# The norm ahead of the last attention in five groups of batches, with token sums on partitions, and one constant load less

## The chip, the cores and the metric

The kernel runs on one core of one Trainium2 chip. The time is the device time of one launch in microseconds (us). Before the change the median of three runs was 1228.99 us (1223.38 to 1231.45).

## The reference

Four layers are applied one after the other to x (16 batches, 128 tokens, 256 features), each added to x: an attention over features with a mask, a GRU over the tokens, a coupled oscillator (four derivative stages per token), and an attention over tokens. The change touches the root-mean-square norm at the head of the fourth:

```python
def _rms_norm(x, g):
    y = xf * jax.lax.rsqrt(jnp.mean(xf * xf, axis=-1, keepdims=True) + EPS)
    return y.astype(x.dtype) * g
scale, shift = jnp.split(emb @ W_emb + b_emb, 2, axis=-1)
xn = _rms_norm(x, g_norm) * (1.0 + scale) + shift
qkv = xn @ W_qkv
# q, k: _rms_norm per head of 16 features; softmax(q k^T / 4) v; then o + o @ W_out
return x + that
```

## The kernel before, in words

Each engine has its own instruction stream, written out by hand with semaphores; there is no planner. SP's queue issues all loads in one order (L364 to L387). The first three loads after the first attention's weights count on the semaphore `later_loaded` (b0, identity16, identity), and so does `select_sb` (L379), a constant of 16 blocks of one-hot rows, issued after the chunks of x and the mask rows. VectorE's first instructions (L1085 to L1089, which make `k_const`) wait for 16 x 4 on `later_loaded`; ScalarE waits for `k_const` before anything else; TensorE waits for the four loads ahead of its slot 12.

The first attention runs in units of four heads of a batch. GpSimd multiplies the keys' rows by the mask (L937) and adds the outputs to `SEQ` (L964); it waits for the load of `SEQ` at unit 2 and for all weights at unit 8 (L995). Then come the input products of the GRU, and a loop over 128 tokens that carries GRU and oscillator together; here TensorE, VectorE and ScalarE hand each step to one another. GpSimd adds each token's results into `SEQ` (L1028), which holds x as [feature within 128, token, half of the features, batch]: neighbouring tokens of one batch lie 32 floats apart.

After the loop the norm runs for all batches at once. ScalarE squares `SEQ` in four pieces of 32 tokens (L853) into `sq3`, which lies in `mask_rows`. TensorE multiplies each block of 8 tokens x 16 batches with a column of 1/256 (L613), which puts sums with (token, batch) on partitions, 16 columns in all. VectorE adds eps (L1321), GpSimd raises to -1/2 (L1061), TensorE transposes (L617), ScalarE copies (L855), and TensorE spreads each row of 128 values to all partitions with `select_sb` (L620, one product for 8 tokens). VectorE multiplies `SEQ` with these (L1325) into `xg`, which lies in `cand_all` in the order token, half, batch. One wait on `xg_ready` then opens the attention.

The last attention is a loop over slots i from -13 to 67, with batch b and group g = divmod(i, 4). Every engine goes through the slots in order. TensorE projects queries and keys of batch b+3 in slots g = 0 and 1 (L631), values in g = 3 (L640); it transposes normed head rows (L650), makes scores (L661), transposes probabilities (L669), multiplies with values (L682), and adds x and the output projection (L696, L698). ScalarE norms batch b+4 in slots g = 3 (L861, two instructions of 128 elements that read one batch of `xg` at a stride of 32 floats), squares the projection (L867), makes high parts and exponentials (L888). VectorE takes maxima, sums the head squares (L1330), scales heads (L1343), subtracts for the low parts (key lows: L1356). GpSimd raises head means to -1/2 (L1066) and copies x back per batch (L1070). So slot -13 holds the norm of batch 0, slots -12 and -11 its projection, slot -10 its head sums, and slot -2 the first scores.

Of the kernel before, what the change touches and what calls it, by code (L numbers as in the profile page):

```python
# [33 lines left out]

L3_SLOTS = range(-13, UNITS + 4)
# [32 lines left out]
def cond_resid_kernel(nc, x_cbn, x_seq, cond_rows, cond_t, wq_t, wk_t, wv_t, b0, w_ih, w_hh, b_ih, b_hh, b_hn,  # L68
                      coupling_t, bias_t, w_emb, b_emb, g_norm, w_qkv, g_q, g_k, w_out, identity_in, identity16_in, row_consts_in, stack_in, select_in, out):
    ctx = ExitStack()  # L70
    with ctx:
# [23 lines left out]
        select_sb = sb("select_sb", [T // 8, T // 8, 128])  # L95
# [73 lines left out]
        mean_eps = sb("mean_eps", [128, T // 8])  # L169
        rstd3 = sb("rstd3", [128, T // 8])  # L170
        rstd_rows = sb("rstd_rows", [T // 8, 128])

        x1_bias = mask_rows[:].rearrange("p b n -> p (b n)")
        sq3 = x1_bias.rearrange("p (k t b) -> p k t b", k=KC, b=B)
        xg = cand_all[:].rearrange("p (t k b) -> p t k b", k=KC, b=B)
# [89 lines left out]
        rstd_rows_ready = sem("rstd_rows_ready")  # L265
        rstd_broadcast_ready = sem("rstd_broadcast_ready")
        rstd_transposed = sem("rstd_transposed")
# [93 lines left out]
        with nc.Block() as block:  # L361
            @block.sync
            def _(sp):
# [15 lines left out]
                sp.dma_start(select_sb[:], select_in).then_inc(later_loaded, 16)  # L379
# [18 lines left out]
            def _(pe):  # L398
# [210 lines left out]
                for g in range(T // 8):  # L609
                    if g % 4 == 0:  # L610
                        pe.wait_ge(squares_ready, g // 4 + 1)
                    for k in range(KC):
                        i = mm(bank[0][:, g:g + 1], sq3[:, k, 8 * g:8 * g + 8].rearrange("p t b -> p (t b)"), mean_ones[:, 0:1], start=(g == 0 and k == 0), stop=(k == KC - 1), skip_group_check=True)  # L613
                i.then_inc(mean_square_ready, 1)

                pe.wait_ge(rstd_ready, 1)
                nc.tensor.transpose(bank[1][0:T // 8, 0:128], rstd3[:], identity[:]).then_inc(rstd_transposed, 1)  # L617
                pe.wait_ge(rstd_rows_ready, 1)
                for g in range(T // 8):
                    i = mm(bank[2 + g // 4][:, (g % 4) * 128:(g % 4) * 128 + 128], select_sb[:, g], rstd_rows[:], start=(g % 4 == 0), stop=True, skip_group_check=True)  # L620
                    if g % 4 == 3:
                        i.then_inc(rstd_broadcast_ready, 1)
                pe.wait_ge(xg_ready, 1)
# [99 lines left out]
            def _(act):  # L723
# [130 lines left out]
                act.wait_ge(rstd_transposed, 1)  # L854
                nc.scalar.activation(rstd_rows[:], bank[1][0:T // 8, 0:128], ACT.Copy).then_inc(rstd_rows_ready, 1)  # L855

                def l3_norm(b):
                    act.wait_ge(xg_ready, 1)
                    at_least(act, v3_projected, b - 1)
                    for k in range(KC):  # L860
                        i = nc.scalar.activation(xn[:, b % 2, k], xg[:, :, k, b], ACT.Identity, scale=gain_shift[:, k, b:b + 1], bias=gain_shift[:, 2 + k, b:b + 1])  # L861
# [59 lines left out]
            def _(pool):  # L921
# [138 lines left out]
                pool.wait_ge(mean_eps_ready, 1)  # L1060
# [411 lines left out]
```

## Time and profile before

| | |
|---|---|
| median of three runs | 1228.99 us |
| profiled execution | 1230.97 us, span 1229.2 us |
| TensorE, VectorE, ScalarE, GpSimd busy | 84%, 81%, 63%, 37% |
| first attention, from ScalarE's first work to the last add | 20.93 to 317 us |
| recurrence ends (last oscillator state) | about 990.5 us |
| last attention to the end | 1017 to 1229 us |
| mean granted TensorE clock | 0.719 (0.50 is the lower level, 1.00 the higher) |

The time contains the span from the first to the last instruction and about 2 us around it. The rows come from the one profiled execution. In them PE is TensorE, PEld its weight loads, DVE VectorE, ACT ScalarE, POOL GpSimd, SPq the queue that issues DMAs. An fp32 product of TensorE is recorded as two instructions.

### The profile page before, as it was taken

How to read it: one execution, taken by the hardware profiler on the slowest of the kernel's cores; microseconds unless marked ns; L12 is line 12 of the kernel's file. 1: busy time of each engine (PE TensorE's matmuls, PEld its weight loads, DVE VectorE, ACT ScalarE, POOL GpSimd, SP SyncE). 2: the span in 40 equal slices, each digit the busy share in tenths (PEclk: the TensorE clock that was granted, in tenths of full speed). 3: DMA queues.
4: the chain of work that ended last, by engine and by line, in shares of the span. 5: the costliest groups of instructions: out<-in, count | busy, mean ns of one | idle time of the engine just before them, and what ended most of it. 6: DMA issues, size and time to landing. Idle time of an engine off the chain costs nothing.

```text
span 1229.2 us, 58190 instructions
## 1 busy us (share of the span) xinstructions
PE 1037.2 (84%) x20273; PEld 802.2 (65%) x20273; DVE 993.4 (81%) x5919; ACT 778.7 (63%) x4134; POOL 456.1 (37%) x1232
## 2 busy tenths in 40 slices
PE   2998888887997888888888888888888877999997
PEld 0444444443447777777777777777777775888885
DVE  0768788787238999999999999999999924988884
ACT  1568788787235666666666666666666624888874
POOL 2446666655502223223222222232232215545540
PEclk9999999999795555555555555555555557999998
DMA  8100000000000000000000000000000000000000
GB/s 318 28 2 1 2 2 2 2 2 2 1 0 3 0 0 0 0 0 0 0 0 0 0 0 0 0 0 0 0 0 0 1 1 1 11 11 15 14 12 17
DMA packets 10871, 13.72 MB, mean 11 GB/s; under 512 B 6036, under 2 KB 8728, under 8 KB 10648
## 3 DMA queue, kind: packets, MB, share of 16 engines
q1 hardware_dynamic: 10792, 12.67, 2.9%
q8 instruction: 49, 0.80, 0.3%
q14 instruction: 30, 0.25, 0.1%
HBM read 10.57 MB, written 2.10 MB: 10 GB/s over the span
## 4 chain that ended last, share of the span: by engine, by line
DVE 43%; PE 32%; ACT 12%; issue 9%; POOL 1%; DMA 1%; SPq 1%; DVEq 0%; ACTq 0%; POOLq 0%
DVE bank L1163 16%; PE bank L451 6%; DVE stage_base L1163 6%; DVE tanh_lo L1194 5%; DVE cubic L1163 4%; DVE q_state L1163 4%; PE bank L518 4%; PE bank L430 3%; ACT bank L808 3%; DVE negmax L1107 3%; ACT probs_t L743 3%; PE bank L661 3%; PE bank L669 2%; PE bank L682 2%; PE bank L631 2%
## 5 line engine op out<-in xcount | busy, mean ns | idle before, releaser
L535 PE MATMUL bank<-tanh_hi,coupling_parts 128*128 128x16 f16 x6144 | 249.8, 176 | 97.4 <-ACT tanh_hi L807 80.7
L535 PEld LDWEIGHTS bank<-tanh_hi,coupling_parts 128*128 128x128 bf16 x6144 | 203.5, 105 | 136.1 <-ACT tanh_hi L807 118.2
L807 ACT ACTIVATE tanh_hi<-bank 128x32 f16<-128x32 f32 x512 | 101.2, 198 | 232.4 <-DVE bank L1163 232.4
L1107 DVE TENSOR_REDUCE negmax<-bank 128x2 f32<-128x512 f32 x256 | 170.5, 688 | 66.2 <-PE bank L430 65.4
L549 PE MATMUL bank<-h_split,w_hh_parts 128*128 128x16 f16 x4608 | 205.6, 175 | 2.4 <-DVE h_split L1190 2.3
L549 PEld LDWEIGHTS bank<-h_split,w_hh_parts 128*128 128x128 bf16 x4608 | 177.6, 105 | 4.3 <-DVE h_split L1190 2.7
L1035 POOL TENSOR_TENSOR p_pairs<-p_terms 128x32 f32<-128x32 f32 x127 | 32.1, 252 | 389.7 <-ACT p_terms L819 389.7
L743 ACT ACTIVATE probs_t<-bank 128x512 f32<-128x512 f32 x256 | 149.1, 601 | 19.6 <-PE bank L435 18.7
L551 PE MATMUL bank<-h_split,w_hh 128*128 128x16 f16 x1536 | 154.1, 174 | 0.0
L541 PE MATMUL bank<-tanh_lo,coupling 128*128 128x16 f16 x2048 | 130.7, 174 | 0.2
L809 ACT ACTIVATE q_squared<-bank 128x32 f32<-128x32 f32 x512 | 116.6, 228 | 0.0
L1194 DVE TENSOR_TENSOR tanh_lo<-bank,tanh_hi 128x32 f16<-128x32 f32 x512 | 97.6, 191 | 3.8 <-ACT bank L808 0.3
L551 PEld LDWEIGHTS bank<-h_split,w_hh 128*128 128x128 f16 x1536 | 100.3, 104 | 0.0
L1163 DVE SCALAR_TENSOR_TENSOR bank<-bank,stage_base 128x32 f32<-128x32 f32 x512 | 99.4, 194 | 0.2
L1163 DVE SCALAR_TENSOR_TENSOR stage_base<-cubic,bank 128x32 f32<-128x32 f32 x512 | 95.6, 187 | 4.5
L808 ACT ACTIVATE bank<-bank 128x32 f32<-128x32 f32 x512 | 98.4, 192 | 0.0
L1163 DVE SCALAR_TENSOR_TENSOR bank<-p_state,drive_scaled 128x32 f32<-128x32 f32 x512 | 97.9, 191 | 0.0
L435 PE MATMUL bank<-q_max_rows,k_rows 32*128 32x256 f16 x512 | 96.9, 288 | 1.1 <-ACT probs_t L743 1.1
L541 PEld LDWEIGHTS bank<-tanh_lo,coupling 128*128 128x128 f16 x2048 | 94.3, 104 | 3.0 <-DVE tanh_lo L1194 0.2
L1066 POOL TENSOR_TENSOR qk_rstd<-qk_mean,minus_half 128x32 f32<-128x32 f32 x16 | 86.8, 5428 | 24.8 <-DVE qk_mean L1332 24.8
L430 PE MATMUL bank<-k_rows,qk_rows 32*128 32x256 f16 x512 | 92.6, 292 | 3.3 <-DVE negmax L1107 2.8
L1163 DVE SCALAR_TENSOR_TENSOR q_state<-bank,stage_base 128x32 f32<-128x32 f32 x512 | 91.5, 179 | 0.2 <-issue 0.2
(168 smaller groups left out, 2799.5 us busy)
## 6 DMA issues: line engine op xcount, KB each, us to landing
mask_rows<-in_cond_rows_dram SPq DMA_DIRECT2D x4, 512.0 KB, 7.7
SEQ<-in_x_seq_dram SPq DMA_DIRECT2D x1, 2048.0 KB, 14.8
out_dram<-v_batch SPq DMA_DIRECT2D x16, 128.0 KB, 1.7
cand_all<-in_x_cbn_dram SPq DMA_DIRECT2D x3, 512.0 KB, 7.8
w_hh_sb<-in_w_hh_dram SPq DMA_DIRECT2D x1, 768.0 KB
w_ih_sb<-in_w_ih_dram SPq DMA_DIRECT2D x1, 768.0 KB
w_qkv_sb<-in_w_qkv_dram SPq DMA_DIRECT2D x1, 768.0 KB
cand_all<-in_x_cbn_dram SPq DMA_DIRECT2D x2, 256.0 KB, 4.2
```

Source lines behind the costliest of these rows:

```text
L430: return mm(bank[i % 3][:, qc * N:(qc + 1) * N], qk_rows[rows, u % 4, 0, qc * 128:(qc + 1) * 128], k_rows[rows, u % 6], start=(qc == 0), s ...
L535: mm(bank[s % 2][:, m * B:(m + 1) * B], coupling_parts[:, part, k, m * 128:(m + 1) * 128], tanh_hi[:, s % 2, k * B:(k + 1) * B], start=(pa ...
L541: i = mm(bank[s % 2][:, m * B:(m + 1) * B], coupling_16[:, k, m * 128:(m + 1) * 128], tanh_lo[:, s % 2, k * B:(k + 1) * B], start=False, s ...
L549: mm(dst, w_hh_parts[:, part, k, columns], h_split[:, k, 0], start=(first and k == 0 and part == 0), stop=False, skip_group_check=True)
L551: i = mm(dst, w_hh_16[:, k, columns], h_split[:, k, 1], start=False, stop=(k == KC - 1), skip_group_check=True)
L743: nc.scalar.activation(probs0_t[:, i % 8].rearrange("p c q -> p (c q)"), bank[3 + i % 2][:], ACT.Exp).then_inc(probs0_t_ready, 1)
L807: activation(tanh_hi[:, s % 2], q_psum(s), ACT.Tanh).then_inc(tanh_hi_ready, 1)
L808: activation(tanh_full[:, s % 2], q_psum(s), ACT.Tanh).then_inc(tanh_full_ready, 1)
L809: activation(q_squared[:, s % 2], q_psum(s), ACT.Square).then_inc(q_squared_ready, 1)
L1107: nc.vector.tensor_reduce(negmax0[:, u % 2, :, j], bank[i % 3][:].rearrange("p (c k) -> p c k", c=KC), AXIS_X, ALU.max, negate=True).then_ ...
L1163: stt = lambda o, i0, sc, i1, op0=ALU.mult, op1=ALU.add: V.scalar_tensor_tensor(out=o, in0=i0, scalar=sc, in1=i1, op0=op0, op1=op1)
L1194: V.tensor_tensor(tanh_lo[:, s % 2], tanh_full[:, s % 2], tanh_hi[:, s % 2], ALU.subtract).then_inc(tanh_lo_ready, 1)
```

## The change

The norm goes by groups of 2, 4, 4, 4 and 2 batches, each with its own squares, sums, eps, power, spread and scaling. The sums have the tokens of one batch on partitions: one column per batch, from `sq3` in the order half, batch, token. The spread needs no transpose, no copy and no `select_sb`: a column of `rstd3`, broadcast over 128 columns, times the identity gives one batch's row on all partitions. So the load of `select_sb` is gone, and the waits on `later_loaded` ask for three loads. `xg` lies in the order half, batch, token. The first two groups' sums and eps stand ahead of the slots; the rest are put into slots -13, -10, -6 and -4 of TensorE and VectorE, and into the batch loop of GpSimd. ScalarE squares all five groups ahead of its slots, after the last add into `SEQ`.

```diff
+X3_GROUPS = ((0, 2), (2, 6), (6, 10), (10, 14), (14, 16))
+MEAN_BANK = (7, 6, 7, 6, 7)
+RSTD_BANK = (4, 5, 2, 6, 7)
...
-        select_sb = sb("select_sb", [T // 8, T // 8, 128])
...
-        sq3 = x1_bias.rearrange("p (k t b) -> p k t b", k=KC, b=B)
-        xg = cand_all[:].rearrange("p (t k b) -> p t k b", k=KC, b=B)
+        sq3 = x1_bias.rearrange("p (k b t) -> p k b t", k=KC, b=B)
+        xg = cand_all[:].rearrange("p (k b t) -> p k b t", k=KC, b=B)
... SP
-                sp.dma_start(select_sb[:], select_in).then_inc(later_loaded, 16)
... TensorE (and the same wait of VectorE)
-                        pe.wait_ge(later_loaded, 16 * 4)
+                        pe.wait_ge(later_loaded, 16 * 3)
...
-                for g in range(T // 8):
-                    if g % 4 == 0:
-                        pe.wait_ge(squares_ready, g // 4 + 1)
-                    for k in range(KC):
-                        i = mm(bank[0][:, g:g + 1], sq3[:, k, 8 * g:8 * g + 8].rearrange("p t b -> p (t b)"), mean_ones[:, 0:1], ...)
...
-                for g in range(T // 8):
-                    i = mm(bank[2 + g // 4][:, (g % 4) * 128:(g % 4) * 128 + 128], select_sb[:, g], rstd_rows[:], ...)
...
-                pe.wait_ge(xg_ready, 1)
+                def x3_mean_squares(c):
+                    pe.wait_ge(squares_ready, c + 1)
+                    at_least(pe, mean_eps_ready, c - 1)
+                    for b in range(*X3_GROUPS[c]):
+                        for k in range(KC):
+                            i = mm(bank[MEAN_BANK[c]][:, b:b + 1], sq3[:, k, b], mean_ones[:, 0:1], ...)
+                    i.then_inc(mean_square_ready, 1)
+                def x3_rstd_rows(c):
+                    pe.wait_ge(rstd_ready, c + 1)
+                    first = X3_GROUPS[c][0]
+                    for b in range(*X3_GROUPS[c]):
+                        i = mm(bank[RSTD_BANK[c]][:, (b - first) * T:(b - first + 1) * T], rstd3[:, b:b + 1].broadcast_to([128, 128]), identity[:], ...)
+                    i.then_inc(rstd_broadcast_ready, 1)
+                x3_mean_squares(0)
+                x3_mean_squares(1)
... TensorE, first in each slot i
+                    if i in (-13, -10):
+                        x3_rstd_rows((-13, -10).index(i))
+                    if i == -10:
+                        x3_mean_squares(2)
+                    if i == -6:
+                        x3_mean_squares(3)
+                        x3_mean_squares(4)
+                    if i == -4:
+                        x3_rstd_rows(2)
+                        x3_rstd_rows(3)
+                        x3_rstd_rows(4)
+                    if i == -2:
+                        pe.wait_ge(xg_ready, 2)
+                    if i == 0:
+                        pe.wait_ge(xg_ready, len(X3_GROUPS))
... ScalarE
-                for c in range(4):
-                    act.wait_ge(x3_ready, T + 1 if c == 3 else T)
-                    nc.scalar.activation(sq3[:, :, 32 * c:32 * c + 32].rearrange("p k t b -> p t k b"), seq[:, 1 + 32 * c:33 + 32 * c], ACT.Square).then_inc(squares_ready, 1)
+                act.wait_ge(x3_ready, T + 1)
+                for first, last in X3_GROUPS:
+                    nc.scalar.activation(sq3[:, :, first:last], seq[:, 1:, :, first:last].rearrange("p t k b -> p k b t"), ACT.Square).then_inc(squares_ready, 1)
... ScalarE, l3_norm(b)
-                    act.wait_ge(xg_ready, 1)
+                    act.wait_ge(xg_ready, [first <= b < last for first, last in X3_GROUPS].index(True) + 1)
-                        i = nc.scalar.activation(xn[:, b % 2, k], xg[:, :, k, b], ...)
+                        i = nc.scalar.activation(xn[:, b % 2, k], xg[:, k, b], ...)
... GpSimd: x3_rstd(0), x3_rstd(1) ahead of its loop, then in it
+                def x3_rstd(c):
+                    pool.wait_ge(mean_eps_ready, c + 1)
+                    columns = slice(*X3_GROUPS[c])
+                    nc.gpsimd.tensor_tensor(rstd3[:, columns], mean_eps[:, columns], minus_half[:, columns], ALU.pow).then_inc(rstd_ready, 1)
...
                 for b in range(-3, B):
+                    if b == -2:
+                        x3_rstd(2)
+                        x3_rstd(3)
+                        x3_rstd(4)
... VectorE
+                def x3_mean_eps(c):
+                    dve.wait_ge(mean_square_ready, c + 1)
+                    nc.vector.tensor_scalar(mean_eps[:, columns], bank[MEAN_BANK[c]][:, columns], EPS, None, ALU.add).then_inc(mean_eps_ready, 1)
+                def x3_scale(c):
+                    dve.wait_ge(rstd_broadcast_ready, c + 1)
+                    first, last = X3_GROUPS[c]
+                    for k in range(KC):
+                        i = nc.vector.tensor_tensor(xg[:, k, first:last], seq[:, 1:, k, first:last].rearrange("p t b -> p b t"), bank[RSTD_BANK[c]][:, 0:(last - first) * T].rearrange("p (b t) -> p b t", t=T), ALU.mult)
+                    i.then_inc(xg_ready, 1)
+                x3_mean_eps(0)
+                x3_mean_eps(1)
... VectorE, first in each slot i
+                    if i in (-13, -10):
+                        x3_scale((-13, -10).index(i))
+                    if i == -10:
+                        x3_mean_eps(2)
+                    if i == -6:
+                        x3_mean_eps(3)
+                        x3_mean_eps(4)
+                    if i == -4:
+                        x3_scale(2)
+                        x3_scale(3)
+                        x3_scale(4)
```

## Rows read from the trace of the kernel before

**Rows 1.** The chain of waits, first 70 us: start us, us, what.

```profile
4.49 0.43 SPq L372
...
9.55 10.48 DMA select_sb<-in_select_in_dram
...
20.93 1.28 ACT L732
```

**Rows 2.** Timeline, start: start us, us, engine, line, operation, shapes, [idle before, releaser].

```profile
20.13 0.16 DVE L1085 CAST b_high<-b_sb 128x1 f16<-128x1 f32 x1 [20.13 <-DMA select_sb<-in_select_in_dram]
...
27.75 0.67 POOL L937 TENSOR_TENSOR k_rows<-qk_rows,mask_rows 128x256 f16<-128x256 f16 x1 [2.18 <-ACT qk_rows L739]
...
52.84 0.80 POOL L964 TENSOR_TENSOR SEQ<-SEQ,y_sb 128x64 f32<-128x64 f32 x1
...
87.19 0.21 POOL L995 TENSOR_TENSOR gate_bias<-b_ih_sb,b_hh_sb 128x4 f32<-128x4 f32 x1
```

**Rows 3.** DMA issues, KB, us to landing; among them the line of L373.

```profile
SEQ<-in_x_seq_dram SPq DMA_DIRECT2D x1, 2048.0 KB, 14.8
...
identity<-in_identity_in_dram SPq DMA_DIRECT2D x1, 64.0 KB, 2.1
...
L373 SPq DMA_DIRECT2D mask_rows<-in_cond_rows_dram x1: 432/432/432, 5.0 to 5.0; - x1
...
DMA to landing us min/median/max: 5.3/5.3/5.3
```

**Rows 4.** Busy time by stretch: stretch, us, engines' busy us, PEclk, DMA share, GB/s.

```profile
60.00:70.00 10.00, 9.58 (x63) 3.73 (x63) 5.78 (x12) 6.22 (x14) 2.95 (x9) 1.00 0.01 3
```

**Rows 5.** The chain of waits, 990 to 1037 us.

```profile
990.76 13.82 PE bank L613 x64
...
1004.86 2.95 POOL rstd L1061
...
1008.59 7.21 PE bank L620 x32
...
1015.82 1.29 DVE cand_all L1325 x2
...
1017.14 1.10 ACT xn L861 x2
...
1018.38 3.76 PE bank L631 x8
...
1022.16 0.61 ACT qk_sq L867
...
1023.84 5.44 POOL qk_rstd L1066
...
1031.42 5.44 POOL qk_rstd L1066
```

**Rows 6.** Lines by shape, 984 us on: count, busy us, mean ns, idle before.

```profile
L1066 POOL TENSOR_TENSOR qk_rstd<-qk_mean,minus_half 128x32 f32<-128x32 f32 x16 | 86.8, 5428 | 24.8 <-DVE qk_mean L1332 24.8
...
L888 ACT ACTIVATE probs_t<-bank,negmax 128x128 f32<-128x128 f32 x256 | 73.4, 384 | 0.0
...
L861 ACT ACTIVATE xn<-cand_all,gain_shift 128x128 f32<-128x128 f32 x32 | 17.9, 623 | 8.6 <-DVE cand_all L1325 8.6
...
L1325 DVE TENSOR_TENSOR cand_all<-SEQ,bank 128x512 f32<-128x512 f32 x8 | 5.1, 684 | 7.2 <-PE bank L620 7.2
...
L853 ACT ACTIVATE mask_rows<-SEQ 128x1024 f32<-128x1024 f32 x4 | 3.9, 1065 | 0.0
```

**Rows 7.** Timeline: last add into SEQ, and the first scores.

```profile
990.78 0.25 POOL L1028 TENSOR_TENSOR SEQ<-SEQ,q_clipped 128x32 f32<-128x32 f32 x1 [4.53 <-DVE q_clipped L1318]
...
1036.94 0.61 PE L661 MATMUL bank<-qk_rows,k_rows 32*128 32x128 f16 x8
```

**Rows 8.** Busy time by stretch, of the ramp and the steady part.

```profile
1018.40:1023.30 4.90, 4.83 (x12) 3.55 (x12) 0.50 (x1) 1.14 (x3) 0.00 (x0) 0.58 0.01 3
...
1063.40:1185.90 122.50, 122.50 (x1536) 103.55 (x1533) 106.74 (x196) 103.51 (x293) 63.82 (x23) 1.00 0.04 13
```

More of the change, by code:

```diff
@@ L606, in _ @@
                 pe.wait_ge(q_clipped_ready, T + 1)
-                for g in range(T // 8):
-                    if g % 4 == 0:
-                        pe.wait_ge(squares_ready, g // 4 + 1)
-                    for k in range(KC):
[L613 to L618, printed above, removed]
-                for g in range(T // 8):
-                    i = mm(bank[2 + g // 4][:, (g % 4) * 128:(g % 4) * 128 + 128], select_sb[:, g], rstd_rows[:], start=(g % 4 == 0), stop=True, skip_group_check=True)
-                    if g % 4 == 3:
-                        i.then_inc(rstd_broadcast_ready, 1)
-                pe.wait_ge(xg_ready, 1)
+                def x3_mean_squares(c):
[3 more added lines that the diff above has]
+                        for k in range(KC):
+                            i = mm(bank[MEAN_BANK[c]][:, b:b + 1], sq3[:, k, b], mean_ones[:, 0:1], start=(b == X3_GROUPS[c][0] and k == 0), stop=(k == KC - 1), skip_group_check=True)
+                    i.then_inc(mean_square_ready, 1)
[3 more added lines that the diff above has]
+                    for b in range(*X3_GROUPS[c]):
+                        i = mm(bank[RSTD_BANK[c]][:, (b - first) * T:(b - first + 1) * T], rstd3[:, b:b + 1].broadcast_to([128, 128]), identity[:], start=(b == first), stop=True, skip_group_check=True)
+                    i.then_inc(rstd_broadcast_ready, 1)
+                x3_mean_squares(0)
+                x3_mean_squares(1)
                 def l3_project(w, b):
@@ L1082, in _ @@
                 dve.wait_ge(first_loaded, 16 * FIRST_LOADS)
-                dve.wait_ge(later_loaded, 16 * 4)
+                dve.wait_ge(later_loaded, 16 * 3)
                 nc.vector.tensor_copy(b0_high[:], b0_sb[:]).then_inc(b0_high_ready, 1)
@@ L1318, in _ @@
                 V.tensor_scalar(q_clipped[:, 0], q_state[:, 0], CLAMP, -CLAMP, ALU.min, ALU.max).then_inc(q_clipped_ready, 1)
-                dve.wait_ge(mean_square_ready, 1)
-                nc.vector.tensor_scalar(mean_eps[:], bank[0][:, 0:T // 8], EPS, None, ALU.add).then_inc(mean_eps_ready, 1)
-                for c in range(4):
+                def x3_mean_eps(c):
+                    dve.wait_ge(mean_square_ready, c + 1)
+                    columns = slice(*X3_GROUPS[c])
+                    nc.vector.tensor_scalar(mean_eps[:, columns], bank[MEAN_BANK[c]][:, columns], EPS, None, ALU.add).then_inc(mean_eps_ready, 1)
+                def x3_scale(c):
                     dve.wait_ge(rstd_broadcast_ready, c + 1)
+                    first, last = X3_GROUPS[c]
                     for k in range(KC):
-                        i = nc.vector.tensor_tensor(xg[:, 32 * c:32 * c + 32, k], seq[:, 1 + 32 * c:33 + 32 * c, k], bank[2 + c][:].rearrange("p (t b) -> p t b", b=B), ALU.mult)
-                i.then_inc(xg_ready, 1)
+                        i = nc.vector.tensor_tensor(xg[:, k, first:last], seq[:, 1:, k, first:last].rearrange("p t b -> p b t"), bank[RSTD_BANK[c]][:, 0:(last - first) * T].rearrange("p (b t) -> p b t", t=T), ALU.mult)
+                    i.then_inc(xg_ready, 1)
+                x3_mean_eps(0)
+                x3_mean_eps(1)
                 def l3_head_means(b):
@@ L1460 @@
         "w_out": by_feature(v["L3_cond_W_out"]),
-        "identity_in": np.eye(128, dtype=np.float32), "identity16_in": np.eye(128, dtype=np.float16), "row_consts_in": rows, "stack_in": stack_selection(), "select_in": np.repeat(np.eye(T // 8, dtype=np.float32)[:, :, None], 128, axis=2),
+        "identity_in": np.eye(128, dtype=np.float32), "identity16_in": np.eye(128, dtype=np.float16), "row_consts_in": rows, "stack_in": stack_selection(),
     }
```

17 lines of the change are left out of this document (6 added, 11 removed).

## The prediction

> **What bounds the kernel now.** I read first where the span begins, since the diff also drops a load. The chain of waits opens with issues on SP's queue and then one 10.48 us piece, the load of select_sb; ScalarE's first work, its table load, starts at 20.93 [rows 1]. The timeline says why: VectorE's first instruction, L1085, sat idle 20.13 us, released by that load [rows 2]. In the code VectorE waits there for four loads on later_loaded (b0, identity16, identity, select_sb), and ScalarE waits for k_const, which VectorE makes next. So nothing of the first attention but one key projection runs before 20 us, for a tile that is not read before 1008 us [rows 5].
>
> Second, the stretch between the recurrence and the last attention. In the chain of waits [rows 5] one engine after the other holds it: 32 mean-square products (64 records, since an fp32 product is recorded twice) 13.82 us, the power on GpSimd 2.95, 16 broadcast products 7.21, the last scaling on VectorE 1.29, and only then, at 1017.14, the first norm on ScalarE. That is 26.4 us after 990.76 in which the attention has not begun. Then comes a ramp: projection, head norms of batch 0 and 1 on GpSimd (5.44 us each), until scores start at 1036.94 [rows 7].
>
> Third, the steady part: in 1063.4 to 1185.9 TensorE is busy the whole time at full clock [rows 8]. The change takes no TensorE work out of it, so whatever the ramp gains early reaches the end only if the ramp ends early; what ScalarE gains there (the norm now reads contiguous data) is hidden under TensorE.
>
> **The start.** Without select_sb, later_loaded is complete with the identity load, issued at 4.49 [rows 1] and 2.1 us in flight [rows 3]: 6.6. VectorE's three small steps took 20.13 to 20.93, ScalarE's start, so ScalarE starts near 7.5 instead of 20.93: **13.4 us earlier**. What is late next? GpSimd's L937 reads the first mask at 27.75 [rows 2], 14.4 after the shift. That load is issued at 5.0 and lands 5.3 later [rows 3], which leaves 4 us for its scaling on VectorE. The first addition into SEQ (L964) moves from 52.84 to 39.4 [rows 2]; the load of SEQ, issued half a us behind select_sb's 9.55 [rows 1], lands 14.8 later [rows 3], by 24.9. The weights are wanted at 87.19 (L995), then 73.8 [rows 2]; the DMA share from 60 to 70 us is 0.01 [rows 4]. No gate moves in, and the later issues each go out one select_sb issue sooner. From there to the end of the recurrence all is compute with unchanged code, so I carry 13.4 through; bounds 10 (contention with loads in flight) and 13.5.
>
> **The squares.** They now wait for the last add into SEQ, which ends at 991.03 [rows 7], so t0 = 991.1. Before, the first three of four waited for one add less. ScalarE does five in order, 4096 elements, and its norm of batch 0 stands behind all five. Contiguous, by L853, 4 x 1.065 = 4.3 us [rows 6]. But the new view steps through tokens, 128 bytes apart. The nearest row is L861, which reads its input in just that way: 623 ns for 128 elements, against 384 for L888 of the same size reading PSUM contiguously [rows 6]. The difference of 239 ns is 1.9 ns an element at most, as L861 also has a scale operand more. I take two thirds, 1.2 ns: 4.3 + 4.9 = 9.2 us, ends at 1000.3; bounds 995.4 (no penalty) and 1003.1 (1.9).
>
> The Trainium skill, "SBUF — State Buffer", section "Door 1: The DMA port swizzle", speaks against the change here: "consecutive accesses to the same 16-byte line hit full bandwidth", and each new line pays. The L861 row agrees in direction; the page has no price for ScalarE, so the sum goes by the row.
>
> **The first group.** Squares of group 0 (512 elements) end at 992.25, of group 1 at 994.55. Mean squares cost 13.82 / 16 = 0.86 us a batch at the half clock [rows 5]: group 0 992.3 to 994.0, group 1 994.6 to 998.05. The power costs by the column: 2.95 us for 16 [rows 5], 5.43 for 32 [rows 6], so 0.155 a column and 0.47 fixed; group 0 takes 0.8, hidden under the products of group 1. On TensorE the rows of group 0 stand behind those products: 2 x 0.45 (7.21 / 16) to 998.95. VectorE scales 2 x 256 elements, by L1325 (684 ns for 512 [rows 6]) 0.4 each plus 1.2 ns an element for the strided SEQ operand, 0.7 each: 1000.4. So norm(0) starts at **1000.5 instead of 1017.14, 16.6 earlier**; with no stride penalty 998.65 (18.5 earlier), with 1.9 ns 1003.1 (14.0). It reads contiguous data now, 0.3 us less for its pair.
>
> **What the interleaved groups give back.** P is the end of the first projection, before 1018.38 + 3.76 = 1022.1 [rows 5]; from it I compare.
> Slot -10: VectorE's scaling of group 1 and mean_eps(2) stand ahead of l3_head_means(0). TensorE makes 4 rows (0.9 at full clock), VectorE scales 2 x 1.3 us, and adds eps once mean squares of group 2 are there. head_means starts at P + 3.9, before at P + 0.7 (after the square of 0.61 [rows 5]): **+3.2**; bounds 2.4 (no penalty) and 4.8 (half clock, where four batches of mean squares take 3.5 us).
> GpSimd: three powers of 4, 4 and 2 columns (1.1 + 1.1 + 0.8) come between the head norms of batch 0 and 1. Between these stood 1031.42 - 1029.28 = 2.1 us idle [rows 5]; the first fits, the others wait for mean_eps(3) behind VectorE's head scaling: **+1.3**, bounds 0.9 and 2.9.
> Slot -4: scaling of groups 2 to 4 on VectorE, 2 x (1.3 + 1.3 + 0.7) = 6.6 us, stands ahead of l3_value_lows(1), l3_key_lows(0) and l3_head_scale(1), and the scores wait for the key lows. GpSimd's 5.43 us for batch 1 covers about half: **+3.4**; bounds 1.0 (contiguous: 3.5 us, nearly all covered) and 6.
> TensorE's part of this, mean squares of groups 2 to 4 and 14 rows, fills gaps while GpSimd works; at half clock it is late by about 2 us more, inside these bounds.
> Clock: granted 0.58 in 1018.4 to 1023.3 and 1.00 in the steady part [rows 8]; the new products lie in what was idle before, so I count nothing either way, and ±2 in the range.
>
> **The sum.** -13.4 - 16.6 - 0.3 + 3.2 + 1.3 + 3.4 = -22.4 us. The profiled execution took 1230.97 (span 1229.2), 2 us above the median of 1228.99; from the median 1206.6, and as the price of stride is my weakest number and more of its range lies on the cheap side of the ramp, I say **1206**. All cheap: -13.4 - 18.8 + 4.3, with 2 for the clock, 1199. All dear: -13.4 - 14.3 + 13.7, 1215.
>
> **Rivals.**
> *Only the start gains* (0.09): the three give-backs eat the ramp, as VectorE is late once per slot and the ramp is a chain of dependent steps. For: the all-dear sum leaves 0.6 us. Against: rows 6 put 26 us of serial work at stake. Time 1228.99 - 13.4 = 1215.6, right at the bound of 1%.
> *Only the ramp gains* (0.07): another load or the fetch of the first instructions holds the first attention at about 20 us, e.g. the last mask or x chunk behind the full queues. Against: the landings in rows 3 and the code's order of use. Time 1229 - 9 = 1220.
> *Slower* (0.03), one mechanism: the stride. 4096 elements on ScalarE and 4096 on VectorE are read 128 bytes apart on or near the path. To end 1% slower, 34.7 us more than my sum is needed, 4.2 ns more an element, 5.4 in all above contiguous. L861's whole duration is 623 / 128 = 4.9 ns an element, fixed part included, so ScalarE at least is excluded by it; VectorE has no such row before. Time 1241 or more. It is the skill's rule on 16-byte lines (named above) at a price several times what ScalarE's row bears out.
> *Better than all cheap* (0.03): the full clock held through the ramp, 1195.
>
> **Numbers.** The forecast has 0.78. Range 1198 to 1216: from below the all-cheap sum to the start alone. Faster by over 1% (under 1216.7; 1% is about what a measurement of this kernel tells from none): 0.78 + 0.03 and most of the first rival, 0.87. Within 1%: the second rival and the rest, 0.10. Slower 0.03.
>
> **What would show it.** VectorE's L1085 starting near 6.7 and released by the identity load, ScalarE's first work near 7.5, and the recurrence ending 13 us earlier. Mean squares in three places; squares of group 1 taking 2.3 us (1.1: the stride is free); the first norm 9.4 us after the last add into SEQ, before 26.1. Scores starting about 37 us after that add, before 45.9 (41 if the ramp gained only half). TensorE busy throughout the steady part for as long as before. It is wrong if VectorE's first instruction is released by a later load, if the scalings of groups 2 to 4 hold the key lows by over 6 us, or if the steady part changes length.

## The result, and the profile after

The changed kernel took 1217.9 us median of four runs (1208.61 to 1223.23) against 1229.01 of before beside it: ratio 0.9883 [0.9837, 0.993]. It is faster by 11 us by the medians (their quotient is 0.991) and by 14 by the ratio, against the 22.4 us of the prediction's sum. Run again later (E1 below) it took 1217.38 against 1227.65: 0.9927 [0.9889, 0.9965], 9 to 10 us faster. A ratio is taken from the fast runs alone, a median from all runs of its series, so the two can differ by some us. The profiled execution took 1223.23, the slowest of its four, with a span of 1221.1 us, and is read below for where work stands rather than for its end.

**The start moved as forecast.** Timeline of the changed kernel, its first instructions and the first add into `SEQ`:

```profile
6.67 0.16 DVE L1108 CAST b_high<-b_sb 128x1 f16<-128x1 f32 x1 [6.67 <-DMA identity<-in_identity_in_dram]
7.46 1.28 ACT L749 ACT_TABLE_LOAD   x1 [7.46 <-DVE k_const L1112]
...
39.42 0.80 POOL L979 TENSOR_TENSOR SEQ<-SEQ,y_sb 128x64 f32<-128x64 f32 x1
```

VectorE's first instruction is now released by the load of `identity`. ScalarE starts at 7.46 in place of 20.93 [rows 1], and the first add stands at 39.42 in place of 52.84 [rows 2]: 13.4 us each. (The last add into `SEQ`, at the other end of the recurrence, came only 2.1 us earlier than before, 988.69 against 990.78.)

**Five us later TensorE stops.** Its timeline in the unit after that add; the last bracket of a row is the idle time before it and what ended it:

```profile
43.04 1.07 PE L449 MATMUL bank<-probs_t,v_batch 128*32 128x256 f32 x16 [0.15 <-issue]
...
44.16 0.27 PE L428 MATMUL bank<-k_rows,qk_rows 32*128 32x256 f16 x1
49.73 0.39 PE L433 MATMUL bank<-q_max_rows,k_rows 32*128 32x256 f16 x1 [5.30 <-issue]
49.92 0.42 PE L422 MATMUL bank<-qk_parts,stack_sb 32*128 32x256 f16 x1
```

The 5.30 us lie inside one slot, between two products with no wait of the program between them, and "issue" means that no semaphore ended them. What arrives just then is in the DMA view of 46 to 50 us (40 slices of 0.1 us, then queues with packets, MB and share of 16 engines):

```profile
GB/s 16 26 27 31 31 21 19 22 23 27 26 12 12 13 18 177 6 6 6 6 6 6 6 6 8 8 7 6 7 7 6 6 7 7 6 7 7 6 7 7
...
q1 hardware_dynamic: 792, 0.05, 11.4%
q8 instruction: 1, 0.02, 1.5%
```

One packet of 16 KB from an instruction queue is transferred from 47.5 us on, and TensorE goes on 2.2 us later. Around it 792 packets of data carry only 0.05 MB: they are the gains of queries and keys (L385 here), loaded in 64-byte pieces. In the trace of before such a packet comes at 46.5 us as well, but there TensorE, 13.4 us later with all its work, comes to this place only at about 57.8 (44.4 + 13.4). If it is the same packet, a fetch that was on time by some 11 us became late by 3, and cost 5.3. That reads as if the packet kept its time while TensorE came earlier; the kernels without pieces below show that it does not.

**Behind the stop the clock is low.** Busy time by stretch in the changed kernel (us; PE, PEld, DVE, ACT, POOL; then PEclk, DMA share, GB/s):

```profile
38.00:44.00 6.00, 5.52 (x60) 2.51 (x59) 5.54 (x12) 3.80 (x8) 3.43 (x9) 1.00 0.08 9
44.00:48.00 4.00, 0.43 (x7) 0.11 (x3) 0.69 (x1) 0.38 (x1) 0.35 (x1) 0.94 0.17 20
...
60.00:70.00 10.00, 9.95 (x76) 4.50 (x75) 5.47 (x12) 5.72 (x12) 4.47 (x13) 0.50 0.00 0
```

TensorE had just reached the full level (the 16 output products took 1.07 us at 43.04, 1.93 before that), stood still, and was granted 0.50 from 47.5 us to 75. At unit 6 the add into `SEQ` is 8.3 us ahead of before (78.57 against 86.89), not 13.4. From there to the last add of the first attention the profile of before took 230.0 us and this one 235.5; but the eleven other traces without a stop in that stretch, all with the same work there, range from 228.6 to 235.8, so these 5.5 us are no effect of the change that one profile could show.

**The ramp.** Timeline of the changed kernel from the last add into `SEQ` to the first scores:

```profile
988.69 0.25 POOL L1043 TENSOR_TENSOR SEQ<-SEQ,q_clipped 128x32 f32<-128x32 f32 x1 [4.53 <-DVE q_clipped L1341]
988.97 7.55 ACT L870 ACTIVATE mask_rows<-SEQ 128x512 f32<-128x512 f32 x5 [1.42 <-POOL SEQ L1043]
...
997.70 0.88 ACT L876 ACTIVATE xn<-cand_all,gain_shift 128x128 f32<-128x128 f32 x2 [1.17 <-DVE cand_all L1352]
...
1005.74 0.69 DVE L1360 TENSOR_REDUCE qk_sum<-qk_sq 128x32 f32<-128x512 f32 x1
...
1010.93 5.12 PE L613 MATMUL bank<-mean_ones,mask_rows 128*128 128x1 f32 x24
...
1020.45 4.86 DVE L1352 TENSOR_TENSOR cand_all<-SEQ,bank 128x512 f32<-128x512 f32 x6 [2.00 <-PE bank L621]
...
1025.55 0.69 DVE L1386 SCALAR_TENSOR_TENSOR qk_rows<-bank,qk_rows 128x512 f16<-128x512 f32 x1
1026.39 0.60 PE L663 MATMUL bank<-qk_rows,k_rows 32*128 32x128 f16 x8 [2.45 <-DVE qk_rows L1386]
```

The first norm comes 9.0 us after the last add (before 26.4 [rows 5, 7]), the scores 37.7 after it (before 46.2), so 8.5 us of the ramp are left at the scores. This profile is the late one: in the six others with the same order in the ramp (E1, E3, E4, E8, E10, E11) the scores come 34.5 to 35.2 us after that add, so 11.0 to 11.7 us are left there. The three scalings of groups 2 to 4 (4.86 us) stand right ahead of the key lows (L1386), for which the scores wait. At the end of the kernel 6.0 us are left (last add to end: 238.4 before, 232.4 here; 230.9 in E1). The steady part runs as before: TensorE is busy throughout a stretch of 122.50 us from 1058.7 us on and does as many instructions in it (1536) as in that of rows 8.

### The profile page after: what moved, and what is told of

It reads as the page before. It is cut to its first block, busy times and chain, and to the rows that moved or that the text cites. A ratio compares the mean times of both kernels' runs of the same rounds, so it can differ in the third digit from the quotient of the medians.

```text
span 1221.1 us, 58201 instructions
## 1 busy us (share of the span) xinstructions
PE 1043.3 (85%) x20272; PEld 803.1 (66%) x20272; DVE 997.6 (82%) x5925; ACT 780.8 (64%) x4134; POOL 457.5 (37%) x1236
## 4 chain that ended last, share of the span: by engine, by line
DVE 44%; PE 33%; ACT 12%; issue 9%; DVEq 0%; SPq 0%; POOL 0%; DMA 0%; ACTq 0%; POOLq 0%
DVE bank L1186 16%; PE bank L449 6%; DVE stage_base L1186 6%; DVE tanh_lo L1217 5%; DVE cubic L1186 4%; DVE q_state L1186 4%; PE bank L516 4%; PE bank L428 3%; DVE negmax L1130 3%; ACT bank L825 3%; PE bank L663 3%; PE bank L633 3%; PE bank L671 2%; ACT probs_t L760 2%; PE bank L684 2%
```

## The experiments

E1 to E4 ran as one series on one chip beside the kernel before (1227.65 us), E5 to E8 as a second on another (1235.83), E9 to E12 as a third on that one again, later (1228.4). The changed order of E7 and E12 ran in both later series and took 1202.19 and 1199.41, while the kernel before moved by 7.4 us between them; so medians of different series compare to 3 to 7 us. "Ratio" is to the kernel before of the same series.

### E1 to E3: the change again, and its two parts

E1 is the changed kernel. E2 is the start alone: the kernel before, with

```diff
-                sp.dma_start(select_sb[:], select_in).then_inc(later_loaded, 16)
+                sp.dma_start(select_sb[:], select_in).then_inc(select_loaded, 16)
... TensorE and VectorE at the start
-  wait_ge(later_loaded, 16 * 4)
+  wait_ge(later_loaded, 16 * 3)
... TensorE, ahead of the products with select_sb
+                pe.wait_ge(select_loaded, 16)
```

E3 is the norm alone: the changed kernel with

```diff
+                sp.dma_start(select_sb[:], select_in).then_inc(later_loaded, 16)
-  wait_ge(later_loaded, 16 * 3)
+  wait_ge(later_loaded, 16 * 4)
```

> The changed kernel once more, for a second profile. Fetch theory: TensorE's stall between two products of one slot (44.4 to 49.7 us, no wait in the program between them) is a late instruction packet, so it comes back at the same place, and the units of the first attention run 8.3 us ahead of the kernel before from unit 6 on, not 13.4. Rival, chance: the stall and the early fall of the clock near 293 us belong to one execution; then this profile has neither, runs 13.4 ahead to the end of the first attention and takes about 1207. Either way the first norm starts 17.3 us earlier after the last add into SEQ (9.0 in place of 26.4).

> The kernel before with only the start changed: select_sb is loaded at the same place but counts on a semaphore of its own, which TensorE waits for ahead of its one use. Both theories: ScalarE's first work near 7.5 us. Fetch theory: the 16 KB instruction packet lands at 46 to 48 us as in both kernels so far, TensorE stalls about 5 us, gain of the first attention 8 us at unit 6, total 4 to 8 us under the kernel before (1221 to 1225 by its median of 1229). Chance: no stall, 13.4 under, 1215.6.

> The changed kernel with the load of select_sb and the wait for it put back (the tile is used by nothing). All theories: ScalarE's first work at 20.9 us, first attention as before, no stall in it; the ramp alone gains 6 us (its end as the changed kernel's profile shows it, with the clock low after the first scores) to 8.5 (at the first scores): 1220.5 to 1223. If the ramp were worth what the prediction said, 9.

Measured: E1 1217.38, 0.9927 [0.9889, 0.9965]; E2 1218.5, 0.9939 [0.9911, 0.9967]; E3 1221.7, 0.9974 [0.9943, 1.0006]. So by medians the start is worth 9.1 us and the norm 5.9 (its interval reaches 1), each by itself and each under its forecast of 13.4 and 9.0. On top of the other part each is worth still less: the start 4.3 (E3 to E1), the norm 1.1 (E2 to E1). The stop of TensorE is there in all three: 3.7 us in E1, and in E2 and E3, timelines of TensorE:

```profile
51.69 0.39 PE L436 MATMUL bank<-q_max_rows,k_rows 32*128 32x256 f16 x1 [6.67 <-issue]
...
61.14 0.39 PE L435 MATMUL bank<-q_max_rows,k_rows 32*128 32x256 f16 x1 [3.11 <-issue]
```

The packet's transfer begins at 47.6 us in E1, 49.4 in E2 and 58.9 in E3, each time 2.2 to 2.3 us ahead of TensorE's next product. So the stop needs neither the new norm's code (E2 has none of it) nor the early start (E3 starts as late as before, and "no stall in it" was expected of it). In E1 unit 6 stands 9.7 us ahead of before, in E2 7.5.

### E4: no small pieces

The changed kernel, with the gains repeated by the host to full rows of 1 KB; nothing else differs.

```diff
-  sp.dma_start(g_qk_sb[:, i], gain.broadcast_to([128, HEADS, D3])).then_inc(weights_loaded, 16)
+  sp.dma_start(g_qk_sb[:, i], gain).then_inc(weights_loaded, 16)
... host
+  "g_q": np.tile(g_q, (128, HEADS, 1)), "g_k": np.tile(g_k, (128, HEADS, 1))
```

> The changed kernel with the two gains of 16 features laid out by the host as full rows, so that their loads are 128 pieces of 1 KB each and not 2048 of 64 bytes. Theory that these small pieces hold up the instruction packet: they are done before 40 us, the packet lands earlier, no stall, units 13.4 us ahead from unit 6 on, 5 to 8 us less than the changed kernel, about 1210. Rival, the packet waits for something else (the large weights, or its request comes late): stall as in the changed kernel, same time within 2 us.

Measured: 1204.34, ratio 0.9829 [0.9786, 0.9872], 13.0 us under E1 where 5 to 8 were expected. The longest idle time of TensorE in the first attention that "issue" ended is 0.2 us. The DMA view of 32 to 34 us of E4 has the packet, at 32.7, 15 us earlier than in the changed kernel:

```profile
DMA packets 13, 0.03 MB, mean 13 GB/s; under 512 B 2, under 2 KB 12, under 8 KB 12
...
q8 instruction: 1, 0.02, 4.0%
```

and unit 6 stands at 66.64, 20.3 us ahead of before (13.4 were expected). The first add stands at 39.46 as in the changed kernel (39.42), so the 11.9 us by which that one is behind at unit 6 (78.57; 10.6 in E1, at 77.24) lie between: 5.3 of stop (3.7 in E1) and 6.6 (6.9) of units at the low level, which lasts to 75 us there (70 in E1) and to 46 in E4. How much of the low level is due to the stop is not shown: E5 and E10 below differ by 5.3 us at unit 6 without any stop, so the price is the 13.0 us of the medians and not this split. With the pieces gone, the late packet and the stop are gone. That does not yet tell the pieces from their place in the queue or from the other source layout; E8 does.

### E8: the same pieces, later

The changed kernel with its pieces, which SP issues only after unit 12:

```diff
+                sp.wait_ge(y0_added, 12)
                 for i, gain in enumerate((g_q, g_k)):
... GpSimd, unit 8
-                        pool.wait_ge(weights_loaded, 16 * WEIGHT_LOADS)
+                        pool.wait_ge(weights_loaded, 16 * (WEIGHT_LOADS - 2))
```

> The changed kernel as it is, its gains still in 64-byte pieces, but SP issues these two loads only after unit 12 of the first attention. Theory A (the pieces stand ahead of TensorE's instruction packet in the DMA queues): the packet lands by about 34 us as it did with rows, no idle time over 1 us between products before 60 us, unit 6 about 20 us ahead of before, the time 1204 to 1207 against 1228 (0.982). Theory B (something else of the row layout made the difference, the broadcast reads from one DRAM row for instance, or chance): the stall of 3 to 7 us is there as before and the time is 1217.

Measured: 1219.64, ratio 0.9864 [0.9812, 0.9916]. The time is Theory B's, the mechanism is Theory A's: up to unit 12 the kernel runs as with rows (unit 6 at 65.21, no stop). Then the pieces are issued, and the stop comes behind them. Timeline of E8, SP and TensorE:

```profile
87.07 0.39 SPq L386 DMA_DIRECT2D g_qk_sb<-in_g_q_dram  x1
87.50 3.80 SPq L386 DMA_DIRECT2D g_qk_sb<-in_g_k_dram  x1
...
100.44 0.30 PE L458 MATMUL bank<-identity,y_t 128*128 128x128 f32 x1
109.51 0.37 PE L458 MATMUL bank<-identity,y_t 128*128 128x128 f32 x1 [8.77 <-issue]
```

The DMA view of E8 from 105 to 110 us (slices of 0.125 us):

```profile
GB/s 7 7 7 7 7 7 7 7 7 9 22 37 47 44 20 19 152 20 19 9 7 6 7 7 10 6 7 6 7 7 6 7 7 7 7 7 7 7 7 7
...
q1 hardware_dynamic: 923, 0.06, 10.7%
q8 instruction: 1, 0.02, 1.2%
```

The packet's transfer begins at 107.1 (92.5 and 90.7 for the same one, the sixth, in E4 and E11), TensorE goes on 2.4 us later (2.2 in the changed kernel). In 109 to 120 us the granted clock is 0.50, and units 12 to 18 take 38.0 us in place of 24.1. The stop went with the pieces to another place and another instruction. I had expected the later place to be harmless and forgot that TensorE fetches there too.

### E5, E6, E10, E11: the two parts without pieces

E5 is the kernel before, E6 the start alone (E2), E10 the norm alone (E3), E11 the whole change (E4), all with E4's edit.

> The kernel before, with the gains of queries and keys loaded as 1 KB rows instead of 64-byte pieces. Theory A (the pieces delay TensorE's instruction packet of 46 to 48 us, and that costs only a kernel that wants it earlier): ScalarE still starts near 20.9 us, unit 0 still ends at 52.8, the first attention is unchanged, the time within 3 us of the kernel before (ratio 0.997 to 1.003). Theory B (pieces in flight slow the first units, whoever runs them): in the kernel with rows unit 6 was 20.3 us ahead of before, 6.9 more than the 13.4 of the earlier start; here it would be those 6.9 ahead, and the time some 7 us less, 1221 against 1228 (0.994).

> The earlier start of the first attention alone (the norm ahead of the last attention as before, select_sb waited for only by its reader), with the gains as 1 KB rows. Theory A (without the pieces nothing holds TensorE up): no idle time over 1 us between products of one unit before 60 us, unit 6 about 20 us ahead of before, the time about 1208 against 1228 (0.984). The changed norm is then worth the difference to the changed kernel with rows: 1208 less 1204, 4 us, if its ramp keeps less than half of the 9.0 forecast, and 9 (this kernel at 1213) if it keeps all. Theory B (the stall has another cause, such as the select_sb load, 2 MB, still ahead in the queue): a stall of 3 to 7 us remains here and the time is that of the early start with pieces, 1218.

> The changed norm ahead of the last attention with the load of select_sb and its wait put back, gains as rows: the ramp alone, without pieces. Theory A (the ramp's worth is the forecast 9.0 less the give-back at the low clock): first attention as in the kernel before (ScalarE's first work near 20.9, unit 6 within 1 us of 86), scores some 35 us after the last add into SEQ in place of 46, the end 8 to 9 us nearer to that add than in the kernel before with rows (238.4); time 8 to 9 us under that kernel, some 0.987 to 0.990 of the kernel before. Theory B (the ramp's gain is given back by a lower clock at its end): the end is under 4 us nearer, ratio 0.99 or more.

> The changed kernel with gains as rows, once more, beside its ramp alone and its two other orders on one chip. If the start is worth 20 to 21 us without the pieces, as unit 6 and the two kernels with the early start say, it is 19 to 21 us under the ramp alone; if only the forecast 13.4, some 13.

| gains as rows | median us | ratio to the kernel before |
|---|---|---|
| E5, before | 1228.16 | 0.9934 [0.9902, 0.9966] |
| E6, start alone | 1214.81 | 0.9836 [0.9793, 0.9880] |
| E10, norm alone | 1219.06 | 0.9921 [0.9884, 0.9957] |
| E11, both | 1205.30 | 0.9826 [0.9779, 0.9872] |

**The start** is worth 13.4 us (E5 to E6, same series) and 13.8 (E10 to E11, same series), 12 by the ratios. That is the forecast's 13.4, and my 20 of E6's and E11's expectations was wrong: I had taken unit 6 of one profile each as the price. Unit 6 of a start that is not early varies by itself, as TensorE reaches the full level sooner or later. Output products (16 a group) around the change of level, first of E5:

```profile
75.35 1.93 PE L451 MATMUL bank<-probs_t,v_batch 128*32 128x256 f32 x16
80.91 1.07 PE L451 MATMUL bank<-probs_t,v_batch 128*32 128x256 f32 x16 [0.47 <-ACT probs_t L743]
```

and of E10, with the same work at nearly the same times:

```profile
57.88 1.94 PE L451 MATMUL bank<-probs_t,v_batch 128*32 128x256 f32 x16
62.82 1.07 PE L451 MATMUL bank<-probs_t,v_batch 128*32 128x256 f32 x16
```

The products become fast 18 us earlier in E10, and unit 6 stands at 80.70 against 86.01, where I had expected 86 for both. E10's ratio also missed its 0.987 to 0.990.

**The norm** is worth 9.1 and 9.5 us by medians of different series (E5 to E10, E6 to E11), 6.3 and 6.7 if the 2.8 us by which E12 lies under E7 are taken off, 7.2 and 7.4 by the traces (last add to end 238.4 in E5 and E6, 231.2 and 231.1 in E10 and E11). By ratios it would be 1.6 and 1.2 (0.13% and 0.10%), since the kernel before itself moved by 7.4 us between the series. I take the traces: 7, with 9.0 forecast. In one series, E6 to E7 is 12.6 us for the norm and a better order, of which E11 to E12 gives the order 5.9; 6.7 are left.

**The pieces** cost the kernel before 7.7 us by the series of E5, and its one profile doesn't show where: unit 6 differs by 0.9 us. Against the three other medians of the kernel before (1229.01, 1227.65, 1228.4) E5 is no faster. Between Theory A (nothing) and 7.7 us it stays open; that a kernel with the late start can lose by them, E3 shows, with its stop of 3.1 us.

**The packet without pieces.** DMA view of E5, 45 to 47 us (slices of 0.05 us):

```profile
GB/s 0 0 0 0 0 0 0 0 0 0 0 0 0 328 0 0 0 0 0 0 0 0 0 0 0 0 0 0 0 0 0 0 0 0 0 0 0 0 0 0
...
q8 instruction: 1, 0.02, 3.0%
```

It is the first packet of that queue, at 45.7 us here and 46.7 in E10, both with the late start, and at 32.6 to 33.1 in the six kernels without pieces and with the early start (E4, E6, E7, E9, E11, E12). So the fetch moves with the start and, without pieces, is 11 to 12 us ahead of the place where TensorE stopped (44.4, and 57.8 with the late start). The pieces held it back by 14 to 17 us in the changed kernel, E1 and E2, by 12 to 13 in E3, and by less than one in the profile of before (46.5). Pieces were in flight at its time in all of these (from 30 to 59 us in the changed kernel, from 31 to 61 before); why the one profile of before got through, and whether other executions of it do, is open.

### E7, E12, E9: the order in the ramp

E7 is E4 with VectorE's scalings spread over the slots; E12 is E7 again.

```diff
-                    if i in (-13, -10):
-                        x3_scale((-13, -10).index(i))
-                    if i == -10:
+                    if i in (-13, -8, -4, -2, -1):
+                        x3_scale((-13, -8, -4, -2, -1).index(i))
+                    if i == -8:
                         x3_mean_eps(2)
...
-                    if i == -4:
-                        x3_scale(2)
-                        x3_scale(3)
-                        x3_scale(4)
```

> The changed kernel with gains as rows, in which VectorE's scalings of groups 1 to 4 stand in slots -8, -4, -2 and -1 in place of -10, -4, -4 and -4 (and its eps of group 2 in slot -8). Theory A (VectorE's order holds the ramp): the first head means come 2 to 3 us earlier after the projection, the key lows wait behind one scaling of 2.4 us rather than three of 4.9 in all; scores start 31 to 33 us after the last add into SEQ instead of 35.2; time 1201 against 1204. Theory B (TensorE's half clock sets the ramp: the mean squares of groups 3 and 4 took 5.1 us and the head rows waited behind them): scores within 1 us of 35.2, the same time.

> VectorE's scalings in slots -13, -8, -4, -2, -1, once more. If the order holds the ramp: 2 to 3 us under the kernel with the order as changed, scores again near 28 us after the last add into SEQ, at whatever clock. If the 28 us of the first profile were a high clock by chance (1.00 between 990 and 1000 us, against 0.68 to 0.84): scores near 33 to 35, the times alike.

Measured: E7 1202.19, 0.9727 [0.9683, 0.9772]; E12 1199.41, 0.9798 [0.9742, 0.9855], 5.9 us under E11 of the same series. Scores come 27.98 us after the last add in both profiles, 34.57 in E11. The chain of waits (start, us, what) of E11 ahead of the scores:

```profile
997.95 1.71 PE bank L642 x4
999.66 1.19 PE bank L621 x8
...
1000.87 2.47 DVE cand_all L1352 x3
...
1003.74 2.00 DVE cand_all L1352 x3
...
1006.07 0.60 DVE qk_rows L1386
```

and of E12, in the stretch of the first projection and both head norms:

```profile
976.77 3.79 PE bank L633 x8
...
982.20 5.44 POOL qk_rstd L1083
...
987.66 1.23 DVE qk_pad L1373
...
990.71 5.41 POOL qk_rstd L1083
```

In E11 the scalings are on the chain; in E12 the chain runs over GpSimd's two powers, and the scalings are beside it. 3.0 us lie between the powers in both; what is won is 2.5 us ahead of the first power (15.4 us after the last add in place of 17.9) and 4.3 behind the start of the second, where the key lows come 3.1 us after it in place of 7.4. Theory A, with more at the scores than its 2 to 3 us. From the last add to the end 3.5 of these 6.6 us are left (231.1 in E11, 227.5 in E12). The granted clock from 985 to 995 us in E12 is 1.00: TensorE's mean squares of groups 3 and 4 now take 2.73 us there; at 0.50 they took 5.12 in the changed kernel. But E11 has them at 2.73 as well and is not early, so it is the order.

E9 is E7 with the rows of group 0 ahead of the mean squares of group 1 on TensorE, and ScalarE's squares of groups 3 and 4 behind its first norm:

```diff
                 x3_mean_squares(0)
-                x3_mean_squares(1)
... slot -13, behind x3_rstd_rows(0)
+                    if i == -13:
+                        x3_mean_squares(1)
... ScalarE, slot -13, behind l3_norm(0)
+                        x3_square(*X3_GROUPS[3])
+                        x3_square(*X3_GROUPS[4])
```

> The changed kernel with gains as rows and VectorE's scalings in slots -13, -8, -4, -2, -1, in which TensorE also makes the rows of group 0 ahead of the mean squares of group 1 (VectorE's eps of group 1 behind scaling 0), and ScalarE squares groups 3 and 4 after its first norm. Theory A (the first norm waits for the rows of group 0, which stand behind the 3.4 us of mean squares of group 1): the first norm comes 7 us after the last add into SEQ in place of 9.0, scores 26 to 27 us in place of 28.0, time 1 to 2 us under the kernel with the order alone. Theory B (the mean squares of group 1, now behind the rows, hold the first projection as long as they held the rows): first norm earlier, first projection and scores within half a us of before, the same time.

Measured: 1200.95, 0.9788 [0.9743, 0.9833]; E12 beside it 1199.41. Timeline of TensorE in E9:

```profile
979.57 1.22 PE L621 MATMUL bank<-identity,rstd 128*128 128x128 f32 x4 [1.13 <-POOL rstd L1085]
980.59 3.41 PE L613 MATMUL bank<-mean_ones,mask_rows 128*128 128x1 f32 x16
983.86 3.76 PE L632 MATMUL bank<-w_qkv_sb,xn 128*128 128x256 f32 x8
```

The first norm comes 6.8 us after the last add (9.0 in E12), but its projection waits behind the mean squares and starts 8.8 after it (10.0 in E12), and even this 1.2 us is gone at the scores, 28.7 after it (28.0): in E9 the granted clock was 0.55 from 985 to 990 us and 0.66 from 995 to 1000. Theory B by its result; what was won ahead of ScalarE's norm, TensorE's queue gave back in half and its clock, as I read it, in the rest. E12 has the lowest median of all these kernels, 29 us under the kernel before of its series (25 by the ratio).

## Why the prediction was half right

- **Start, -13.4.** Right as a price: 13.42 at the first add, 13.4 and 13.8 of the whole time without pieces. Wrong as a step: "No gate moves in ... so I carry 13.4 through", with 10 as the low bound. Beside the pieces 8.3 were left at unit 6 of the changed kernel and 9.1 of the time of E2, and the recurrence ended 2.1 us earlier (6.2 in E1) and not 13. I listed semaphores and loads as gates and left out TensorE's own fetch, which the program doesn't name. I had the hint: rivals name "the fetch of the first instructions", at 0.07, but against it I set landings of data only. The fetch became a gate beside the core's own loads: its packet has a lead of 11 to 12 us on TensorE, at either start, and the pieces took 14 to 17. That the late start was safe from this is not shown: the profile of before has no stop, that of E3 has one. On the fetch the Trainium skill, "Runtime: NRT & Kernel Launch", section "Instruction fetch mechanics", says that instructions come in 16 KiB blocks through a DMA queue of the sequencer, and that the cost of crossing to the next is "mostly hidden". The trace agrees on the block (16 KB on the queue named instruction) and differs on the cost here: 3.1 to 8.8 us in five profiles with pieces, none over 0.3 us in the first attention of the eight kernels without, nor in the profile of before.
- **Clock, ±2, and nothing either way.** Mis-sized, at two places. Behind the stop of 5.3 us the grant was 0.50 for 27 us. And in the ten us from the first scores on (stretch, us; PE, PEld, DVE, ACT, POOL; PEclk, DMA share, GB/s; first before, then E1):

```profile
1036.90:1046.90 10.00, 9.10 (x90) 6.81 (x90) 8.60 (x14) 8.26 (x23) 6.02 (x2) 1.00 0.01 2
...
1019.10:1029.10 10.00, 9.86 (x47) 7.62 (x48) 5.92 (x10) 4.99 (x14) 6.00 (x2) 0.51 0.00 0
```

  TensorE is busy in both, but at the half level it gets through half as many instructions; the 43 that are missing are some 4.8 us at the rate of before (an estimate: 10 x 43 / 90). The three other profiles with the old norm have 1.00 there too (E2, E5, E6), the six others with the changed kernel's order 0.51 to 0.66. From the scores to the end E1 takes 196.4 us, before 192.2: these 4.1 us of what the ramp gained are given back, and the clock is where I would put them. It is not isolated: E2, at 1.00 behind the scores, takes 195.8.
- **Squares, 9.2 us, and the price of stride.** Measured 7.55. Per line and shape in the changed kernel (count, busy us, mean ns):

```profile
L1352 DVE TENSOR_TENSOR cand_all<-SEQ,bank 128x512 f32<-128x512 f32 x6 | 5.8, 1028 | 8.2 <-PE bank L621 8.2
L870 ACT ACTIVATE mask_rows<-SEQ 128x1024 f32<-128x1024 f32 x3 | 5.6, 1931 | 0.0
```

  Against 684 and 1065 ns read without the stride [rows 6] that is 0.67 ns an element on VectorE and 0.85 on ScalarE, where I took 1.2 for both. The rival that the stride makes it slower is out: it needed 5.4.
- **First norm, 9.4 after the last add's end.** Measured 8.8 (9.0 from its start).
- **Give-back, 3.2 + 1.3 + 3.4.** The first head means come 3.3 after the projection's end (1002.40) and 0.7 before: +2.7 against 3.2. GpSimd's powers lie between the head norms as said; in this profile 5.0 us part those in place of 2.1, the dear bound (+2.9), as the mean squares of groups 3 and 4 ran at the half level, 5.12 us. In the six other profiles with this order these took 2.73 and 3.0 us part the head norms, the cheap bound (+0.9). The scalings took 4.86 in place of 6.6. So at the scores 8.5 us are left here and 11.0 to 11.7 in the six others, where the sum has 9.0. At the end it is 6.0 here, 7.5 in E1, 7.2 and 7.4 without pieces: the ramp was worth more than I forecast where it ends, and less at the end of the kernel.
- **The sum.** -22.4 forecast. With the pieces gone the changed kernel is 23.3 and 23.1 us under the kernel before of its series (E4, E11; 21 by the ratios). By parts it is -13.6 for the start and -7 for the norm, -20.6. The pieces cost the changed kernel 13.0 us (E1 to E4), and no term of the sum stands for them: -20.6 + 13.0 = -7.6, where -10.3 and -11 were measured. The 3 us between would be what the pieces cost the kernel before, inside the 0 to 7.7 that E5 leaves open. The mechanism of both gains was right, and one cost is missing from the sum.
- **The range.** 1217.9 lies 2 us above its upper end of 1216; by the ratio, 0.9883 of 1228.99 = 1214.6, it lies inside. Either way that it came so close is luck: the dear end stood for a ramp that gains nothing, and the ramp kept 7 us while the pieces took 13. That end was also added up wrongly: it has 13.4 for the start and not its own low bound of 10, and nothing for the clock's 2 us; with both it is 1220. (The 26 us that the first rival cites from rows 6 stand in rows 5.)
- **Rivals.** "Only the ramp gains" came true in kind, not in size: a fetch held the first attention, but at 44 us and not at 20, and took about a third of the start by itself (9.1 of 13.4 left in E2, 8.3 at unit 6 of the changed kernel).

## What to carry to other kernels

An engine's own instruction packets are a gate that the program doesn't name: when work is moved to another time, look beside its semaphores and loads at when these packets come, how far ahead of their use, and what shares the DMA engines with them there. Loads that replicate a short row into many small pieces are the first thing to lay out otherwise, even where nobody waits for their data (13.0 us here). And where side steps are put into a ramp, spread them so that none stands ahead of the step on the chain: the same five scalings, in other slots, were worth 5.9 us by medians and 3.5 by the traces. What a ramp gains at its end is not yet gained at the kernel's end: look at the clock behind it.

## What the runs showed of the hardware that was not expected

- 64-byte pieces, 4096 for 256 KB, held back a 16 KB instruction packet of the same core in five of six profiles: with the early start it came at 47.5 to 49.4 us beside them and at 32.6 to 33.1 without them, with the late start at 58.9 in E3 against 45.7 and 46.7, and at 107.1 against 90.7 and 92.5 when they were issued at 87. In the profile of before it came at 46.5 beside them.
- The packet has no fixed time: with a start 13.4 us earlier it comes 13 us earlier (32.6 to 33.1 against 45.7 and 46.7, without pieces).
- TensorE goes on 2.2 to 2.4 us after the transfer of such a packet begins, in all five profiles with a stop.
- The profile's rows show the granted clock as 1.00 from the first microsecond in all kernels, but the record behind them begins only with the first rise, between 40.5 and 80.4 us. Until then the same 16 products take 1.93 us, and 1.07 after it. In the first stretch the level is read from durations.
- The same unchanged units, at nearly the same times, had fast products from 62.8 us in one profile and from 80.9 in another; a difference of unit times between two single profiles is no price by itself.
